# Expert outputs gathered by rank into the accumulators while the last experts run, and weighted with the activation

## The chip, the cores and the metric

One core of one Trainium2 chip. The metric is device time in microseconds (us) of one execution of the whole program. It is given as the median over runs; the profile is one more execution of the same program, with a time of its own.

## The reference

One transformer layer on 4 x 512 tokens of width 512: modulated layer norm, latent attention of 16 heads, then a mixture of experts on N = 2048 tokens. The part that the change touches, cut to its core:

```python
probs = softmax(h @ router_w.T)                     # (N, 16)
top_vals, top_idx = top_k(probs, 4)
top_vals = top_vals / max(sum(top_vals), 1e-9)
comb = zeros((N, 16)).at[arange(N)[:, None], top_idx].add(top_vals)
g = einsum('nh,ehi->eni', h, w_gate)                # I_MOE = 352
u = einsum('nh,ehi->eni', h, w_up)
y = einsum('eni,eih->enh', silu(g) * u, w_down)
routed = einsum('enh,ne->nh', y, comb)
shared = silu(h @ sh_gate) * (h @ sh_up) @ sh_down
out = x + gb * (routed + sigmoid(h @ sh_gate_w) * shared)
```

Every token has 4 of 16 experts; only those are computed.

## The kernel before

Five blocks of code, each an own list of instructions for TensorE (PE), VectorE (DVE), ScalarE (ACT), GpSimd (POOL) and SyncE (SP), with semaphores between them and a barrier of all engines between two blocks: weight setup, attention, shared experts, routed experts, combination. There is no scheduler: each engine does its list in the order in which it is written.

**Shared experts** (`shared_block`). The 1408 columns of the shared expert are done in 6 stages of 2 chunks of 128 columns (the last of 1), each stage for 4 batches of 512 tokens: 24 blocks, 44 chunks m. A chunk is an up product (24 matmuls), `activate` and `act_low` on VectorE; a block ends with a down product and `add_outputs`, which gathers it in `acc` (16 tiles of 128 tokens x 512). Weights are kept as a high and a low float32r part: VectorE makes the high one (`split_high`), GpSimd the low one (`split_low`), from one raw buffer that SyncE fills first with the gate and up part and then, once GpSimd has split that, with the down part. Between these, VectorE works out the routing: softmax, `top_four`, `members` (which expert a token has), `weights`, `take_counts`, `tile_list`, `places` (the row of each token's copy in the sorted list) and `slot_experts`. Then GpSimd scatters the token rows: `put(n)` writes the rows of token tile n // 4 for its n % 4th expert to the scratch tensor `xs`, three puts a chunk from m = 10 on. Token rows come in a ring of ROW_RING = 3 tiles. `xs` was filled with zeros during attention, by one DMA per batch.

**Routed experts** (`routed_block`). `xs` is sorted by expert, each expert padded to whole tiles of 128 rows: SLOTS_ALL = 79 slots at most, of which the last may be empty. `slots` runs `body(j, par)` for each: TensorE does up(j) (24 matmuls), turns the rows of slot j+1 (L1676), does down(j-1) (9 matmuls) and turns the activation of slot j (L1710); ScalarE does silu, the high parts and the copy of the output to `y`; VectorE multiplies (L1730) and makes the two low parts (L1723, L1735); SyncE loads the rows of slot j+3 once those of j+1 are turned (L1582) and stores output j-1 to the scratch tensor `y` (L1586). GpSimd splits the expert weights two experts ahead into three buffers (L1626, L1629): for expert e it waits until the last slot of expert e-3 is done (`slots_done`), and loads raw weights (L1611).

**Combination** (`combine_block`). For each of the 16 token tiles GpSimd gathers 4 times 128 rows of `y` by an indirect DMA (L1791), in a ring of R = 4 tiles; VectorE multiplies each by its weight and adds it to `acc` (L1802), multiplies by the gate `gb` (L1805) and adds `x1` (L1807); SyncE stores the tile. GpSimd may not gather tile i before VectorE has added the rows of tile i-4.

## Time and profile before

| | us |
|---|---|
| median of 3 runs (2288.64 to 2290.47) | 2290.11 |
| the profiled execution's own time | 2289.07 |
| its span, from the first to the last instruction | 2287.2 |
| TensorE busy over the span | 1951.1 |
| VectorE busy | 1147.5 |
| GpSimd busy | 693.7 |
| ScalarE busy | 607.2 |

TensorE is busy for 85% of the span. The granted clock is that of TensorE as a share of full speed. The share of busy time is an average over stages; what follows is read stage by stage, in the rows below.

### The profile page before, as it was taken

The numbers are of one execution on the slowest core, as the hardware profiler recorded it, in microseconds if no ns is written. First come the engines' busy times: TensorE is split into PE (matmuls) and PEld (weight loads), VectorE is DVE, ScalarE is ACT, GpSimd is POOL, SyncE is SP. The second block draws the span as 40 slices with busy tenths as digits, with TensorE's granted clock in tenths as the row PEclk, the third lists the DMA queues.
The fourth block names the chain that finished last, engine by engine and source line by source line (L and its number), as shares of the span: only waits on it lengthen the run. The fifth ranks groups of instructions, "written<-read, shape, count | busy, mean of one in ns | idle before, by whom it ended". The sixth has DMA issues, their size and how long they took to land. (4 is left out here: it accounts for less than half of the span.)

```text
span 2287.2 us, 33429 instructions
## 1 busy us (share of the span) xinstructions
PE 1951.1 (85%) x10164; PEld 1633.4 (71%) x10165; DVE 1147.5 (50%) x2620; ACT 607.2 (27%) x1444; POOL 693.7 (30%) x685
## 2 busy tenths in 40 slices
PE   6679996799968999689985999999799999999910
PEld 4357775677756777577774788888699999999900
DVE  3646665466655666456664654443422222222247
ACT  1223332333323333133331111111122322322300
POOL 1231122111131111312113125540544555550066
PEclk8889997899979999699996999999899999999955
DMA  8540012511034001431013414420444444422277
GB/s 264 194 127 28 28 39 79 155 31 32 33 105 135 29 28 39 138 96 35 28 35 135 186 56 147 152 101 5 152 155 154 151 159 154 148 83 73 76 233 238
DMA packets 128661, 242.37 MB, mean 106 GB/s; under 512 B 12377, under 2 KB 55385, under 8 KB 125870
## 3 DMA queue, kind: packets, MB, share of 16 engines
q1 hardware_dynamic: 106568, 163.40, 21.6%
q0 software_dynamic: 13296, 68.17, 8.4%
q10 hardware_dynamic: 8698, 9.51, 1.4%
q8 instruction: 59, 0.97, 0.2%
q14 instruction: 40, 0.33, 0.0%
HBM read 155.29 MB, written 85.75 MB: 105 GB/s over the span
## 5 line engine op out<-in xcount | busy, mean ns | idle before, releaser
L657 ACT ACTIVATE probs<-ps_attn,nmx 128x128 f32<-128x128 f32 (+3 forms) x256 | 135.3, 528 | 462.2 <-DVE nmx L930 460.9
L592 POOL TENSOR_TENSOR qr_lo<-qr_full,qr_hi 128x512 fp32r<-128x512 f32 x64 | 82.3, 1286 | 485.4 <-DVE qr_hi L915 485.4
L64 PE MATMUL ps_routed<-wt_hi,h_tile_hi 128*128 x632 | 211.8, 335 | 10.5 <-DVE h_tile_lo L1723 4.9
L66 PE MATMUL ps_routed<-wt_hi,h_tile_lo 128*128 x632 | 204.7, 324 | 0.0
L65 PE MATMUL ps_routed<-wt_lo,h_tile_hi 128*128 x632 | 204.6, 324 | 0.0
L906 DVE TENSOR_TENSOR pt_lo<-ps_attn,pt_hi 128x128 fp32r<-128x128 f32 (+3 forms) x256 | 123.4, 487 | 84.0 <-ACT pt_hi L651 83.9
L608 POOL TENSOR_TENSOR xt<-xt,gated 128x512 f32<-128x512 f32 x64 | 82.3, 1286 | 262.7 <-DVE gated L989 262.7
L1629 POOL TENSOR_TENSOR wt_lo<-raw,wt_hi 128x704 fp32r<-128x704 f32 (+1 forms) x105 | 156.4, 1521 | 0.0
L1730 DVE TENSOR_TENSOR act<-silu,ps_routed 128x352 f32<-128x352 f32 x79 | 41.3, 522 | 221.7 <-PE ps_routed L66 221.7
L64 PE MATMUL ps_shared<-h_hi,gu_hi 128*128 128x512 f32 x352 | 137.9, 392 | 11.6 <-POOL gu_lo L1206 11.6
L755 PE MATMUL ps_attn<-ident,probs 128*128 128x128 f32 x640 | 109.9, 277 | 43.0 <-DVE ctx_lo L906 38.6
L65 PE MATMUL ps_shared<-h_lo,gu_hi 128*128 128x512 f32 x352 | 137.7, 391 | 0.0
L66 PE MATMUL ps_shared<-h_hi,gu_lo 128*128 128x512 f32 x352 | 137.5, 391 | 0.0
L928 DVE TENSOR_REDUCE mx<-ps_attn 128x1 f32<-128x128 f32 (+3 forms) x256 | 124.0, 484 | 25.6 <-PE ps_attn L66 25.6
L64 PEld LDWEIGHTS ps_routed<-wt_hi,h_tile_hi 128*128 128x128 f32 x632 | 119.8, 190 | 19.8 <-issue 19.8
L1626 POOL CAST wt_hi<-raw 128x704 fp32r<-128x704 f32 (+1 forms) x105 | 69.0, 700 | 186.7 <-PE ps_routed L66 185.6
L755 PEld LDWEIGHTS ps_attn<-ident,probs 128*128 128x128 f32 x640 | 76.3, 141 | 62.6 <-issue 45.8
L65 PEld LDWEIGHTS ps_routed<-wt_lo,h_tile_hi 128*128 128x128 f32 x632 | 119.8, 190 | 0.0
L66 PEld LDWEIGHTS ps_routed<-wt_hi,h_tile_lo 128*128 128x128 f32 x632 | 119.6, 189 | 0.0
L1791 POOL DMA_INDIRECT yk<-scratch_y,slot x64 | 71.9, 1123 | 148.8 <-PEq L1749 129.6
L1735 DVE TENSOR_TENSOR a_lo<-ps_routed,a_hi 128x384 fp32r<-128x384 f32 x79 | 44.1, 558 | 142.9 <-ACT a_hi L1655 142.9
L64 PE MATMUL ps_attn<-kv_hi,qc_hi 128*128 128x256 f32 (+2 forms) x256 | 100.8, 394 | 15.1 <-POOL qr_lo L592 14.9
(255 smaller groups left out, 5218.0 us busy)
## 6 DMA issues: line engine op xcount, KB each, us to landing
raw<-in_w_exp POOLq DMA_DIRECT2D x14, 2176.0 KB, 9.3
head_w_in<-scratch_head_w SPq DMA_DIRECT2D x64, 384.0 KB, 3.0
scratch_xs<-zeros SPq DMA_DIRECT2D x4, 5120.0 KB, 24.3
rows_in<-scratch_xs SPq DMA_DIRECT2D x80, 256.0 KB, 2.6
scratch_y<-y SPq DMA_DIRECT2D x79, 256.0 KB, 2.0
wmod<-in_wmod ACTq DMA_DIRECT2D x6, 1024.0 KB, 7.9
scratch_head_w<-head_w SPq DMA_DIRECT2D x16, 384.0 KB, 2.6
xn<-in_x SPq DMA_DIRECT2D x5, 1024.0 KB, 6.2
```

The source lines that it names most:

```text
L64: nc.tensor.matmul(out, w_hi, x_hi, start=start, stop=False)
L65: nc.tensor.matmul(out, w_hi, x_lo, start=False, stop=False)
L66: return nc.tensor.matmul(out, w_lo, x_hi, start=False, stop=stop)
L592: nc.gpsimd.tensor_tensor(qr_lo[:, par, :], qr_full[:, :], r32(qr_hi[:, par, :]), ALU.subtract).then_inc(qr_lo_ready, 1)
L608: nc.gpsimd.tensor_tensor(xt[:, tile, :], xt[:, tile, :], gated[:, tile % 2, :], ALU.add).then_inc(x_added, 1)
L657: nc.scalar.activation(probs[:, par, i, 0:(i + 1) * P], ps[:, S0 + i, 0:(i + 1) * P], ACT.Exp, bias=nmx[:, par, i:i + 1], scale=SCALE, acc ...
L755: last = nc.tensor.transpose(ps[:, TURN[i], c * P:(c + 1) * P], probs[:, par, i, c * P:(c + 1) * P], t["ident"][:, :])
L906: nc.vector.tensor_tensor(out, bank, r32(hi), ALU.subtract).then_inc(ready, 1)
L928: nc.vector.reduce_max(mx[:, par, i:i + 1], ps[:, S0 + i, 0:(i + 1) * P], AX.X).then_inc(mx_ready, 1)
L1626: nc.gpsimd.tensor_copy(wt_hi[:, buf, cols], raw[e % 2][:, cols]).then_inc(w_hi_ready, 1)
L1629: nc.gpsimd.tensor_tensor(wt_lo[:, buf, cols], raw[e % 2][:, cols], r32(wt_hi[:, buf, cols]), ALU.subtract).then_inc(w_lo_ready, 1)
L1791: nc.gpsimd.indirect_dma_start(yk[:, i % R, k, :], None, d["y"], bass.IndirectOffsetOnAxis(ap=t["slot"][:, i, k:k + 1], axis=0)).then_inc( ...
```

## The change

1. **The gathers add, and run by rank.** A token's four experts are numbered by their order among the 16 (rank 0 is the lowest; `ranks`, `rank_slots`, table `rank_slot`). A token's expert of rank r is at most number 12 + r. So once the stores of all slots of experts 0 to 12 + r have landed (`stores_done`, a count for each of the two store semaphores), all rows of rank r are there. GpSimd, behind its last weight split, gathers the 16 tiles of rank 0, then of 1, 2 and 3. The gather is an indirect DMA with `compute_op=ALU.add` into `acc` itself. Ranks 0 to 2 wait for their stores, and ranks 1 to 3 for the rank before; rank 3 waits for all stores, with 4 semaphores in a ring.
2. **The combination block is gone.** Its two last operations (L1850, L1853) stand behind VectorE's slots; the loads of `x1` and `gb` stand behind GpSimd's last two splits, into the raw weight buffers.
3. **The weights are applied with the activation.** A row of `xs` is 528 long (XW = H + E): 512 of the token and its 16 combination weights, which are copied in by a GpSimd tensor_copy per tile before the scatter. In each slot VectorE picks the slot's expert's column (`take_weight`: two operations), and L1827 is a scalar_tensor_tensor that multiplies by it.
4. **Outputs go back into `xs`**, into columns 0 to 511 of the slot's own rows; the tensor `y` is gone. SyncE waits for `weight_ready` too before it loads new rows.
5. ROW_RING is 2 instead of 3; the identity for the routed block is loaded in the shared block, and `members` waits for it too; zeros are written in pieces of 132 instead of 128; two semaphores of the setup block stand for four.

The core of the diff:

```diff
-        ROW_RING = 3
+        ROW_RING = 2
...
+            sp.dma_start(t["ident_moe"][:, :], d["ident"]).then_inc(consts_loaded, 16)
             sp.dma_start(t["raw0"][:, :], d["w_exp"][0]).then_inc(t["raw0_loaded"], 16)
...
+                    pool.wait_ge(placed[i % ROW_RING], 16 * TOPK * (i // ROW_RING))
+                if k == 0:
+                    nc.gpsimd.tensor_copy(rows[:, i % ROW_RING, H:XW], comb[:, i, :]).then_inc(weighted, 1)
+                    pool.wait_ge(weighted, i + 1)
                 nc.gpsimd.indirect_dma_start(
                     d["xs"], bass.IndirectOffsetOnAxis(ap=t["slot"][:, i, k:k + 1], axis=0),
                     rows[:, i % ROW_RING, :], None).then_inc(placed[i % ROW_RING], 16)
...
             def members():
-                dve.wait_ge(consts_loaded, 16 * 4)
+                dve.wait_ge(consts_loaded, 16 * 5)
...
-                step(nc.vector.tensor_tensor(t["weights"][:, :, :], top[:, :, 0:TOPK],
-                                             wide(pinv[:, :], TOPK), ALU.mult))
+                step(nc.vector.tensor_tensor(comb, probs[:, :, :], member[:, :, :], ALU.mult))
+                step(nc.vector.tensor_tensor(comb, comb, wide(pinv[:, :]), ALU.mult))
+
+            def ranks():
+
+                step(nc.vector.tensor_tensor(rank, top_id[:, :, :], top_id[:, :, 0:1].to_broadcast([P, NT, TOPK]),
+                                             ALU.is_gt))
+                for k in range(1, TOPK):
+                    step(nc.vector.tensor_tensor(picked, top_id[:, :, :],
+                                                 top_id[:, :, k:k + 1].to_broadcast([P, NT, TOPK]), ALU.is_gt))
+                    step(nc.vector.tensor_tensor(rank, rank, picked, ALU.add))
...
+                nc.gpsimd.memset(t["acc"][:, :, H:XW], 0.0)
...
-                sp.dma_start(d["y"][bass.ds(j * P, P)], y[:, par, :]).then_inc(y_stored[par], 16)
+                sp.dma_start(d["xs"][bass.ds(j * P, P), 0:H], y[:, par, :]).then_inc(y_stored[par], 16)
...
                     hold(sp, turned, j + 2, passed)
+                    hold(sp, weight_ready, j + 2, passed)
...
+            def add_rows(i, rank, done):
+                nc.gpsimd.indirect_dma_start(
+                    acc[:, i, :], None, d["xs"],
+                    bass.IndirectOffsetOnAxis(ap=t["rank_slot"][:, i, rank:rank + 1], axis=0),
+                    compute_op=ALU.add).then_inc(done, 16)
+
+            for rank in range(TOPK - 1):
+
+                e = E - TOPK + rank
+                for par in range(2):
+                    count = pool.value_load(t["stores_done"][0:1, par, e:e + 1], min_val=0, max_val=SLOTS_ALL // 2 + 1)
+                    hold(pool, y_stored[par], count * 16 + SEED, passed)
+                if rank >= 1:
+                    pool.wait_ge(ranked, 16 * NT * rank)
+                for i in range(NT):
+                    add_rows(i, rank, ranked)
+            for par in range(2):
+                after(pool, y_stored[par], (LAST + 2 - par) // 2 * 16)
+            pool.wait_ge(ranked, 16 * NT * (TOPK - 1))
+            for i in range(NT):
+                if i >= R:
+                    pool.wait_ge(summed, 2 * (i - R) + 1)
+                add_rows(i, TOPK - 1, last_ranked[i % R])
...
+            def take_weight(j, par):
+                nc.vector.scalar_tensor_tensor(picked[:, par, :], ids[:, :], t["slot_expert"][:, bass.ds(j, 1)],
+                                               rows_in[:, par, H:XW], ALU.is_equal, ALU.mult).then_inc(picked_ready, 1)
+                dve.wait_ge(picked_ready, j + 1)
+                nc.vector.tensor_reduce(weight[:, par:par + 1], picked[:, par, :], AX.X, ALU.add).then_inc(weight_ready, 1)
...
-                nc.vector.tensor_tensor(act[:, 0:IM], silu[:, :], ps[:, U + 2 * par + 1, 0:IM], ALU.mult).then_inc(
-                    act_ready, 1)
+                dve.wait_ge(weight_ready, j + 1)
+                nc.vector.scalar_tensor_tensor(act[:, 0:IM], ps[:, U + 2 * par + 1, 0:IM], weight[:, par:par + 1],
+                                               silu[:, :], ALU.mult, ALU.mult).then_inc(act_ready, 1)
                 if not last:
                     h_low(j + 1, 1 - par)
+                    after(dve, act_ready, j)
+                    take_weight(j + 1, 1 - par)
...
+            dve.wait_ge(x1_loaded, 16 * 2 * B)
             for i in range(NT):
+                b = i // TT
+                dve.wait_ge(last_ranked[i % R], 16 * (i // R + 1))
+                nc.vector.tensor_tensor(acc[:, i, 0:H], acc[:, i, 0:H], gb[:, b, :], ALU.mult).then_inc(summed, 1)
+                dve.wait_ge(summed, 2 * i + 1)
+                out = x1[b // 2][:, b % 2, i % TT, :]
+                nc.vector.tensor_tensor(out, out, acc[:, i, 0:H], ALU.add).then_inc(summed, 1)
```

How the instructions stand. **GpSimd behind the split of the last expert**, before (`yk` takes the gathered rows; the row that is not a DMA is the change of block):

```order
L1626 CAST wt_hi<-raw 128x704 x3
L1626 CAST wt_hi<-raw 128x512 x3
L1629 TENSOR_TENSOR wt_lo<-raw,wt_hi 128x704 [waits wt_hi_ready] x4
L1629 TENSOR_TENSOR wt_lo<-raw,wt_hi 128x512 [waits wt_hi_ready] x3
L1495 UNCONDITIONAL_BRANCH
L1785 UNCONDITIONAL_BRANCH [waits barrier_Pool_Activation_PE_DVE_SP_gather]
L1791 DMA yk<-scratch_y,slot 128x512 x16
L1791 DMA yk<-scratch_y,slot 128x512 [waits summed]
```

and now (L1703 is `add_rows`, L1712 the read of a store count):

```order
L1698 DMA raw<-scratch_x 128x4x512
L1699 DMA gb<-scratch_mod_rows 128x512
L1712 TENSOR_LOAD stores_done
L1712 ISA x2
L74 ISA
L1712 TENSOR_LOAD stores_done [waits y_stored0]
L1712 ISA x2
L74 ISA
L1703 DMA acc<-scratch_xs,rank_slot 128x528 [waits y_stored1]
L1703 DMA acc<-scratch_xs,rank_slot 128x528 x15
L1712 TENSOR_LOAD stores_done
L1712 ISA x2
```

The gathers of a rank stand in front of the end of the slots, behind counts of landed stores, and there is no change of block ahead of them.

**VectorE in the slot loop**, one body before:

```order
L1730 TENSOR_TENSOR act<-silu,ps_routed 128x352 [waits silu_ready2,up_mm2]
L1721 REGISTER_ALU
L1723 TENSOR_TENSOR h_tile_lo<-ps_routed,h_tile_hi 128x512 [waits h_tile_hi_ready]
L1735 TENSOR_TENSOR a_lo<-ps_routed,a_hi 128x384 [waits a_hi_ready]
L1730 TENSOR_TENSOR act<-silu,ps_routed 128x352 [waits silu_ready2,up_mm2]
```

and one now:

```order
L1827 SCALAR_TENSOR_TENSOR act<-ps_routed,slot_weight,silu 128x352 [waits weight_ready,silu_ready2,up_mm2]
L1811 REGISTER_ALU
L1813 TENSOR_TENSOR h_tile_lo<-ps_routed,h_tile_hi 128x512 [waits h_tile_hi_ready]
L1603 REGISTER_ALU
L1818 ISA [waits act_ready2]
L1818 SCALAR_TENSOR_TENSOR picked<-slot_ids,slot_expert,rows_in 128x16
L1821 TENSOR_REDUCE slot_weight<-picked 128x1 [waits picked_ready]
L1834 TENSOR_TENSOR a_lo<-ps_routed,a_hi 128x384 [waits a_hi_ready]
L1827 SCALAR_TENSOR_TENSOR act<-ps_routed,slot_weight,silu 128x352 [waits weight_ready,silu_ready2,up_mm2]
```

Two small operations on 16 columns stand between the low part of the rows and that of the activation.

**SyncE at the start of the shared block**, before (`raw` is expert 0's weights, then the next stage of the shared weights):

```order
L1182 DMA h_hi<-scratch_h_hi 128x4x512
L1182 DMA h_lo<-scratch_h_lo 128x4x512
L1192 DMA token_rows<-scratch_h_rows 128x512 x3
L1193 DMA raw<-in_w_exp 128x4352
L1172 DMA raw<-in_w_sgu 128x2048 [waits w_lo_ready]
```

and now:

```order
L1188 DMA h_hi<-scratch_h_hi 128x4x512
L1188 DMA h_lo<-scratch_h_lo 128x4x512
L1198 DMA token_rows<-scratch_h_rows 128x512 x2
L1199 DMA ident_moe<-in_ident 128x128
L1200 DMA raw<-in_w_exp 128x4352
L1178 DMA raw<-in_w_sgu 128x2048 [waits w_lo_ready]
```

The identity's load, for which `members` on VectorE waits, stands behind the loads of all tokens and rows.

## Rows read from the trace of the kernel before

**Rows 1.** The page, part 2: tenths busy in 40 slices of the span.

```profile
PE   6679996799968999689985999999799999999910
...
POOL 1231122111131111312113125540544555550066
```

**Rows 2.** Groups of instructions, 2000 to 2290 us: busy us, mean ns | idle before, releasers.

```profile
L1791 POOL DMA_INDIRECT yk<-scratch_y,slot x64 | 71.9, 1123 | 148.8 <-PEq L1749 129.6 <-issue 17.4 <-DVE acc L1802 1.8
...
L1802 DVE SCALAR_TENSOR_TENSOR acc<-yk,weights,acc 128x512 f32<-128x512 f32 x64 | 48.1, 751 | 35.3 <-DMA yk<-scratch_y,slot 33.6
...
L1805 DVE TENSOR_TENSOR acc<-acc,gb 128x512 f32<-128x512 f32 x16 | 11.1, 692 | 0.6
```

**Rows 3.** Timeline of the end: start us, us, engine, line, op, idle before.

```profile
2181.30 0.60 ACT L1645 ACTIVATE y<-ps_routed 128x512 f32<-128x512 f32 x1 [3.14 <-PE ps_routed L66]
...
2185.16 1.04 POOL L1791 DMA_INDIRECT yk<-scratch_y,slot  x1 [129.62 <-PEq L1749]
...
2284.07 0.69 DVE L1807 TENSOR_TENSOR x_in<-x_in,acc 128x512 f32<-128x512 f32 x1
```

**Rows 4.** The gathers of line 1791.

```profile
DMA to landing us min/median/max: 3.8/4.8/9.0
```

**Rows 5.** DMA issues of the whole span: count, KB each, median us to landing.

```profile
scratch_xs<-zeros SPq DMA_DIRECT2D x4, 5120.0 KB, 24.3
...
rows_in<-scratch_xs SPq DMA_DIRECT2D x80, 256.0 KB, 2.6
...
scratch_y<-y SPq DMA_DIRECT2D x79, 256.0 KB, 2.0
...
token_rows<-scratch_h_rows SPq DMA_DIRECT2D x3, 256.0 KB, 11.2
```

**Rows 6.** Timeline of GpSimd, the last expert's weights.

```profile
2040.54 4.60 POOL L1626 CAST wt_hi<-raw 128x704 fp32r<-128x704 f32 x7 [19.17 <-PE ps_routed L66]
2045.11 10.44 POOL L1629 TENSOR_TENSOR wt_lo<-raw,wt_hi 128x704 fp32r<-128x704 f32 x7
```

**Rows 7.** Windows: length, busy us of each engine, TensorE's granted clock, DMA share, GB/s.

```profile
1260.00:1270.00 10.00, 10.00 (x45) 8.26 (x44) 7.92 (x57) 1.83 (x3) 2.23 (x2) 1.00 1.05 392
...
2100.00:2150.00 50.00, 49.70 (x292) 45.42 (x291) 13.59 (x23) 14.89 (x29) 0.00 (x0) 1.00 0.24 74
```

**Rows 8.** Timeline of one slot of the routed loop.

```profile
2113.74 0.52 DVE L1730 TENSOR_TENSOR act<-silu,ps_routed 128x352 f32<-128x352 f32 x1 [2.98 <-PE ps_routed L66]
...
2114.54 0.34 SPq L1582 DMA_DIRECT2D rows_in<-scratch_xs  x1
...
2114.81 0.69 DVE L1723 TENSOR_TENSOR h_tile_lo<-ps_routed,h_tile_hi 128x512 fp32r<-128x512 f32 x1 [0.54 <-ACT h_tile_hi L1639]
...
2116.07 0.49 PE L1710 MATMUL ps_routed<-ident_moe,act 128*128 128x128 f32 x3
...
2116.32 0.41 PE L64 MATMUL ps_routed<-wt_hi,h_tile_hi 128*128 x1
...
2117.21 0.35 SPq L1586 DMA_DIRECT2D scratch_y<-y  x1
```

**Rows 9.** Shared experts' start: timeline of SyncE and VectorE, then TensorE's waits.

```profile
1265.61 3.86 SPq L1192 DMA_DIRECT2D token_rows<-scratch_h_rows  x3
...
1271.67 1.80 DVE L1369 TENSOR_TENSOR chosen<-expert_ids,top_id 128x256 f32<-128x256 f32 x4
...
1285.34 0.69 DVE L1441 TENSOR_TENSOR act_full<-act_full,ps_shared 128x512 f32<-128x512 f32 x1 [4.77 <-ACT act_full L1251]
...
PE ps_shared L64 <- DVE member L1393: 2.5, 1, 2.5
```

**Rows 10.** GpSimd's timeline among the scatters: a split, and the one after it.

```profile
1377.64 1.29 POOL L1206 TENSOR_TENSOR gu_lo<-raw,gu_hi 128x512 fp32r<-128x512 f32 x1
...
1388.09 1.28 POOL L1206 TENSOR_TENSOR dn_lo<-raw,dn_hi 128x512 fp32r<-128x512 f32 x1 [4.63 <-DVE dn_hi L1337]
```

**Rows 11.** SyncE's queue after the first fill, issued at 109 us.

```profile
148.34 19.25 SPq L544 DMA_DIRECT2D head_w_in<-scratch_head_w  x3
```

156 lines of the change are left out of this document (76 added, 80 removed).

## The prediction

> **What bounds the kernel now.** I read the busy slices first. In the last two slices of 57 us TensorE is all but idle, and GpSimd is busy for six tenths of them [rows 1]: there is a tail without matmuls. The timeline of the end gives its size: ScalarE's last copy of an expert output starts at 2181.30, the first gather of the combination at 2185.16, and VectorE's last addition ends at 2284.76, 2.4 before the span's end [rows 3]. So 102 of 2287.2 us belong to the combination. Inside it GpSimd issues 64 gathers of 1.12 us on average, with some 0.3 between two [rows 2]: 64 x 1.42 = 91 us. VectorE needs 4 x 0.75 + 2 x 0.69 = 4.4 us for a tile, 70 us for 16, and waits 33.6 us for gathered rows [rows 2]. The tail is bound by the issue of gathers. Before it the routed slots are bound by TensorE: busy 49.70 of 50 us at a granted clock of 1.00, which is 2.4 GHz [rows 7]. GpSimd has nothing to do there after the last expert's split, which starts its casts at 2040.54 and ends at 2055.55 [rows 6], until 2185.16: 129.6 us of idle [rows 3].
>
> **The cover for 48 gathers.** The cast at 2040.54 waited for the last slot of expert 12 [rows 6], and that is also what rank 0 needs. So rank 0 waits for nothing once GpSimd is free. Behind the splits stand four DMA issues, which I price like a gather's, 1.1 each, so rank 0 starts at about 2060. From there to the end of the last store there are 124 us. Ranks 1 and 2 need experts 13 and 14, one slot taking about 7 us and an expert 4 or 5 slots, so they are free at about 2070 and 2105. At 1.42 us a gather, 48 take 68 us and end near 2130 (rank 2 begins at 2105). Up to 2.6 us a gather they stay hidden (124 / 48).
>
> **The new tail.** The last copy ends at 2181.90, its store lands 2.0 later [rows 5], and GpSimd waits for that itself instead of a barrier and a new block: first gather of rank 3 at 2184.3, 0.9 earlier than now. Then per tile one gather, two VectorE operations (2 x 0.69 with some 0.03 after each = 1.45 [rows 2, 3]) and one store. Which sets the pace?
> - Issue on GpSimd: 1.42, as before.
> - VectorE: 1.45. This is the low end.
> - The ring of four: landing 4.8 [rows 4], plus 0.7 for the multiplication and 0.3 for the next issue, is 5.8 for four tiles, 1.45 each; with the longest landing of 9.0, 2.5.
> - The DMA engines. At full share they moved 392 GB/s [rows 7]. A plain gather of 0.27 MB and a store of 0.26 MB take 1.35 us. No row shows a DMA that adds; it must read the accumulator as well, which I count as another 0.27 MB: 0.80 MB, 2.05 us. Two such extra passes and the slower mean of a loaded queue give 3.0, my high end.
>
> I take 2.0 a tile, nearest to the byte count. Sum: 2184.3 + 15 x 2.0 + 4.8 for the last landing + 1.4 + 2.4 = 2222.9, against 2287.2: **-64.3 us**. VectorE's 64 weighted additions (48.1 us [rows 2]) go entirely; their cover was the gathers.
>
> The Trainium skill, page "Collectives: The Full Stack", section "The bandwidth ceiling: the fold count and why AG ≠ RS ≠ AR", states that an addition in the DMA path is slower than a copy because it needs two source reads, at about half the copy's rate; no row here shows it, and by it a tile costs what I took, while the plain-copy price would end 8 us earlier. The Trainium skill, page "DMA: Bandwidth & Descriptors", section "How a descriptor splits into AXI transactions", speaks against rows of 528 elements: 2112 bytes start off a 256-byte boundary in three of four cases and fetch bytes that are not used, some 8% more by my estimate from it; that would be 0.1 us a gather, 1.7 us later in all. No row here has such a pitch.
>
> **The slot loop, 79 times.** The output's weight now comes in with the activation: a scalar_tensor_tensor instead of a tensor_tensor, 0.06 longer by 0.75 against 0.69 for 512 columns [rows 2]. It would end at 2114.32, still before VectorE's next operation at 2114.81, which waited 0.54 for ScalarE [rows 8], and TensorE needs it at 2116.07. `take_weight` follows, behind the low part of the rows, which ends at 2115.50; two operations on 16 columns, each of which I bound by 0.1 and 0.3, end by 2116.1. TensorE's next up product starts at 2116.32 and needs none of them. Behind them on VectorE stands the low part of the activation, which waits for ScalarE until after 2117. Cost 0. SyncE holds its row load from 2114.54 to about 2116.1, and behind that the store, issued at 2117.21 [rows 8]: still in time. The rows are needed two slots later, and landed 2.6 after issue [rows 5]. If VectorE's slack of about 1 us were gone, each slot would pay the excess.
>
> **The shared block.** `members` started at 1271.67 [rows 9] and now waits for the identity, issued behind two row loads at about 1268.5; those landed 11.2 after issue [rows 5], so it is free near 1279, 7 us late. Seven small steps of the ranks and one more for the weights add about 2.6. VectorE had 4.77 us of idle before its operation at 1285.34, but TensorE already waited 2.5 for the counts at 1297 [rows 9]. Stepping through VectorE's list with these durations, the counts come 0.5 to 2 us later: I take +1. If the identity lands 5 us later still, +6. The added steps in `slot_experts` and `rank_slots` (some 17 of 0.2 to 0.3) lie in the idle times after them: 0.
>
> GpSimd's scatters: with two row buffers instead of three a new tile's rows, loaded only after the last scatter of the one before, are waited for: about 3 us, 14 times, over 22 chunks. The splits for the next stage stand in the same queue. The one that ended at 1378.93 frees the raw buffer, and the part loaded into it is split from 1388.09, after 4.63 us of waiting for VectorE [rows 10]; one 3 us wait ahead of it leaves 1 to 2 us. Cost 0, and if it fails, VectorE waits and TensorE hardly does.
>
> **The rest.** One memset of 16 x 16 columns between the blocks: +0.2. Fills in pieces of 528 bytes instead of 512 landed in 24.3 us [rows 5]; the next DMA on that queue is issued at 148.34 [rows 11], 15 us after the fill of 109 us: 0 up to 60% more. The x1 and gate loads move beside the slots, where the engines move 74 GB/s [rows 7]: 0.
>
> **Sum.** -64.3 + 1.0 + 0.2 = -63.1. The profiled execution took 2289.07, 1.9 more than its span and 1.0 less than the median; 2290.11 - 63.1 = **2227.0 us**. A difference under 0.2%, 4.6 us, can't be told from none.
>
> **The rivals.**
> 1. *The adding costs the DMA engines nothing to speak of*: pace 1.45, landing 3.8, 9 us earlier: 2218. For it, plain gathers kept 1.42 beside other traffic; against it, the accumulator must be read. 0.2.
> 2. *The gathers disturb the slots*: row loads come late, or VectorE's two operations push the low part. 18 slots from 2060 on by 0.5 us give 2236; 79 slots by 0.3 give 2251. Against it, the slack above. 0.15.
> 3. *The added gather costs between 2.6 and 3.4 us*: the first 48 are no longer hidden; at 3.0 the end is 2060 + 192 + 8.6 plus 1.2, which is 2262, so 2265 in the median. 0.10.
> 4. *Slower than before*: the adding gather costs over 3.4 us. Then GpSimd's queue of 64 from 2060 sets the end: (2287 - 2060 - 9 - 1) / 64 = 3.4 is the point. At 4.0 the end is 2326, 2329 in the median. For it, only that no row shows an adding DMA; against it, it is three times the plain one. 0.06.
> 5. *The ranks don't run ahead*: were their waits met only by the last store, all 64 would stand behind 2184: 2184 + 64 x 2.0 + 9, some 2324. Each rank waits for the count of its own expert, and stores land in order of slots, so 0.02.
>
> **Chances.** The forecast has 0.47, rival 1 0.2, 2 0.15, 3 0.10, 4 and 5 0.08. Faster by over 0.2%: 0.92; slower: 0.07; the same: 0.01. The range goes from rival 1's end with no cost in the shared block (2217) to pace 3.0 with a landing of 9.0 and 5 in the shared block (2184.3 + 45 + 9 + 3.8 + 5.2 + 2.9 = 2250), with 2 at each side for the spread of runs: 2215 to 2252. It leaves out rivals 3 to 5.
>
> **What would show it.** Right: one group of 64 gathers, 48 of them between 2060 and 2150; the first of the last 16 about 2184; a pace of 2.0 with VectorE waiting for the DMA; TensorE still over 99% busy in the slots; a wait of `members` for the identity near 7 us. Wrong: gaps before TensorE's up products, GpSimd's rank 2 still issuing at 2184, or more than 2.6 us from one gather to the next.

## The result, and the profile after

The changed kernel takes 2260.72 us (median of 4 runs, 2256.41 to 2262.48) against 2289.38 before: a ratio of 0.987, 95% interval 0.9855 to 0.9889. It is 29 us faster where 62 to 63 were forecast, and 2260.72 lies above the range of 2215 to 2252. The profiled execution took 2256.41 with a span of 2254.4; the span before was 2287.2, so the traces differ by 32.8 where the sum said 63.1. 30.3 us are missing, and all but 0.4 of them can be placed between landmarks of the two traces.

First the steps that the forecast named. Groups of GpSimd and VectorE in the changed kernel, from 1600 us on (busy us, mean ns, then idle before and its releaser):

```profile
L1703 POOL DMA_INDIRECT acc<-scratch_xs,rank_slot x64 | 100.5, 1570 | 60.6 <-DMA scratch_xs<-y 28.0 <-issue 17.1 <-DMA acc<-scratch_xs,rank_slot 13.6
...
L1818 DVE SCALAR_TENSOR_TENSOR picked<-slot_ids,slot_expert,rows_in 128x16 f32<-128x16 f32 x79 | 66.3, 840 | 0.0
L1827 DVE SCALAR_TENSOR_TENSOR act<-ps_routed,slot_weight,silu 128x352 f32<-128x352 f32 x79 | 46.1, 584 | 220.4 <-PE ps_routed L68 220.4
L1834 DVE TENSOR_TENSOR a_lo<-ps_routed,a_hi 128x384 fp32r<-128x384 f32 x79 | 43.9, 556 | 93.8 <-ACT a_hi L1746 93.8
L1821 DVE TENSOR_REDUCE slot_weight<-picked 128x1 f32<-128x16 f32 x79 | 13.4, 170 | 2.7
```

There is one group of 64 gathers, as forecast. The activation is 584 ns long where it was 522, as forecast. But L1818, the first of `take_weight`'s two operations, has a mean of 840 ns. It is the smallest data operation of the slot, 16 columns. The view of its tile tells what the mean hides:

```profile
L1818 DVE SCALAR_TENSOR_TENSOR picked<-slot_ids,slot_expert,rows_in x79: 221/226/8865, 1639.2 to 2199.9; 128x16 f32<-128x16 f32 x79
```

Half of the 79 last 0.226 us or less, and one lasts 8.865. The timelines of VectorE and GpSimd around it:

```profile
1723.84 0.69 DVE L1813 TENSOR_TENSOR h_tile_lo<-ps_routed,h_tile_hi 128x512 fp32r<-128x512 f32 x1 [0.48 <-ACT h_tile_hi L1730]
1724.45 8.87 DVE L1818 SCALAR_TENSOR_TENSOR picked<-slot_ids,slot_expert,rows_in 128x16 f32<-128x16 f32 x1
1733.35 0.17 DVE L1821 TENSOR_REDUCE slot_weight<-picked 128x1 f32<-128x16 f32 x1
1733.44 0.55 DVE L1834 TENSOR_TENSOR a_lo<-ps_routed,a_hi 128x384 fp32r<-128x384 f32 x1
1733.90 0.57 DVE L1827 SCALAR_TENSOR_TENSOR act<-ps_routed,slot_weight,silu 128x352 f32<-128x352 f32 x1
```

```profile
1718.27 4.60 POOL L1688 CAST wt_hi<-raw 128x704 fp32r<-128x704 f32 x7 [18.77 <-PE ps_routed L68]
1722.84 10.44 POOL L1691 TENSOR_TENSOR wt_lo<-raw,wt_hi 128x704 fp32r<-128x704 f32 x7
```

The long pick ends at 1733.32. GpSimd's row of seven subtractions, one after the other from 1722.84, ends at 1733.28. Behind the pick on VectorE stands the low part of the activation, a_lo, and TensorE's down products need that. The row on TensorE's waits from 1640 to 2060 us shows that they waited for it twice:

```profile
PE ps_routed L66 <- DVE a_lo L1834: 8.4, 2, 4.2
```

A wait of 4.2 us is not the whole price of a long pick, which made its pair of slots 6.8 us longer. Behind each of the two waits TensorE's granted clock was 0.50, which is 1.2 GHz, for some 6.8 us, where it had been 1.00 while TensorE worked; the second such stretch begins at 1921.2. The window, with its length, each engine's busy time, TensorE's granted clock (0.50), the DMA share and GB/s:

```profile
1733.40:1740.20 6.80, 6.06 (x17) 5.09 (x18) 2.54 (x7) 1.09 (x2) 0.56 (x1) 0.50 0.84 279
```

The down products behind the wait follow one another every 0.43 us, where it was 0.23 to 0.24 a slot earlier. So of the 13.6 us that the two pairs lost, 8.4 are waits, and I put the other 5.2 down to the lower clock.

Most picks that met a subtraction got off lightly. Laid against the single subtractions, 27 of the 79 picks started while one ran, and together they lasted 48 us longer than undisturbed. Each ended 0.03 to 0.04 us behind the end of a subtraction: 12 at the first end, 12 at the second, one at the fourth, and the two long ones at the seventh, the last of the row. Outside the two pairs no slot ahead of the gathers is longer than 7.6 us. A pick that got in at the first end, and the subtraction that it met:

```profile
1689.37 0.57 DVE L1818 SCALAR_TENSOR_TENSOR picked<-slot_ids,slot_expert,rows_in 128x16 f32<-128x16 f32 x1
1688.20 1.71 POOL L1691 TENSOR_TENSOR wt_lo<-raw,wt_hi 128x704 fp32r<-128x704 f32 x1
```

That subtraction ended at 1689.91, and six more followed it at once. The runs do not show why one pick gets in at the first end and another only at the last.

Now the landmarks (start of an operation, before, then after):

| Landmark | before | after | lost to here beyond the forecast |
|---|---|---|---|
| x1 store of the last batch | 1225.36 | 1228.65 | 3.3 |
| memset behind the shared block | 1623.10 | 1629.76 | 5.7 |
| cast of expert 3, end of expert 0 | 1676.40 | 1683.63 | 6.0 |
| cast of expert 15, end of expert 12 | 2040.54 | 2066.20 | 24.5 |
| first gather of rank 3 (2184.3 forecast) | | 2214.11 | 28.6 |
| end of the span (2222.9 and 1.2 forecast) | 2287.2 | 2254.4 | 30.3 |

The third column is the delay of the changed kernel less the +1.0 of the shared block and the +0.2 of the memset that the forecast had. Three fifths, 18.4 us, went between 1684 and 2066. There two pairs of slots take 20.7 us each where most take 13.9 (the starts of the activation at 1722.78 and 1733.90 are 11.12 apart): 13.6 us. The remaining 4.8 are mostly a steady loss: a pair took 13.76 before.

Last the stretch beside the gathers, and the tail. Windows, with the length, each engine's busy time, TensorE's granted clock, the DMA share and GB/s:

```profile
2085.00:2120.00 35.00, 34.62 (x204) 31.67 (x203) 10.92 (x26) 10.59 (x21) 24.85 (x16) 1.00 1.08 262
2155.00:2190.00 35.00, 33.40 (x195) 30.27 (x195) 10.73 (x25) 10.20 (x20) 24.66 (x16) 1.00 0.96 194
2214.00:2254.00 40.00, 0.00 (x0) 0.00 (x0) 22.16 (x32) 0.00 (x0) 26.31 (x16) 0.51 0.94 213
```

GpSimd's timeline at the starts of rank 0, 1 and 3, then VectorE's last tile:

```profile
2085.02 1.68 POOL L1703 DMA_INDIRECT acc<-scratch_xs,rank_slot  x1 [0.95 <-issue]
...
2121.72 1.54 POOL L1703 DMA_INDIRECT acc<-scratch_xs,rank_slot  x1 [7.28 <-DMA acc<-scratch_xs,rank_slot]
...
2214.11 1.54 POOL L1703 DMA_INDIRECT acc<-scratch_xs,rank_slot  x1 [27.66 <-DMA scratch_xs<-y]
2215.96 1.54 POOL L1703 DMA_INDIRECT acc<-scratch_xs,rank_slot  x1 [0.30 <-issue]
```

```profile
2250.54 0.69 DVE L1850 TENSOR_TENSOR acc<-acc,gb 128x512 f32<-128x512 f32 x1 [0.70 <-DMA acc<-scratch_xs,rank_slot]
2251.27 0.69 DVE L1853 TENSOR_TENSOR raw<-raw,acc 128x512 f32<-128x512 f32 x1
```

The overlap works as forecast: three ranks are gathered beside the slots, 25 us late like everything by then, and GpSimd still sat idle for 27.66 us before rank 3. The tail from there is 40.3 us against 38.6 forecast. But while they run, the DMA engines are at a share of 0.96 to 1.08 and move only 194 to 262 GB/s (a share of 0.24 at 74 GB/s there before [rows 7]).

### The profile page after: what moved, and what is told of

Its sections match the earlier page's. It is cut to its first block and busy times, and to the rows that moved or that the text cites. A ratio compares the mean times of both kernels' runs of the same rounds, so it can differ in the third digit from the quotient of the medians.

```text
span 2254.4 us, 33827 instructions
## 1 busy us (share of the span) xinstructions
PE 1965.4 (87%) x10164; PEld 1644.0 (73%) x10165; DVE 1179.7 (52%) x2740; ACT 607.3 (27%) x1444; POOL 732.2 (32%) x711
## 5 line engine op out<-in xcount | busy, mean ns | idle before, releaser
L1827 DVE SCALAR_TENSOR_TENSOR act<-ps_routed,slot_weight,silu 128x352 f32<-128x352 f32 x79 | 46.1, 584 | 220.4 <-PE ps_routed L68 220.4
L1703 POOL DMA_INDIRECT acc<-scratch_xs,rank_slot x64 | 100.5, 1570 | 60.6 <-DMA scratch_xs<-y 28.0
L653 ACT ACTIVATE pt_hi<-ps_attn 128x128 fp32r<-128x128 f32 (+3 forms) x256 | 107.7, 432 | 14.2 <-PE ps_attn L757 14.2
## 6 DMA issues: line engine op xcount, KB each, us to landing
scratch_xs<-zeros SPq DMA_DIRECT2D x4, 5280.0 KB, 37.3
```

Of the source, the lines that this page charges most:

```text
L653: nc.scalar.activation(pt_hi[:, 0:i + 1, i * P:(i + 1) * P], ps[:, TURN[i], 0:(i + 1) * P].rearrange("p (k q) -> p k q", q=P), ACT.Copy).t ...
L1703: nc.gpsimd.indirect_dma_start(acc[:, i, :], None, d["xs"], bass.IndirectOffsetOnAxis(ap=t["rank_slot"][:, i, rank:rank + 1], axis=0), com ...
```

## The experiments

Two theories stood against each other for the long picks. **Theory 1:** the pick waits because both its data inputs lie in SBUF (the memory of the tiles), as GpSimd's subtraction's do, and not one of them in PSUM (the memory of TensorE's products, `ps`). **Theory 2:** any further operation of VectorE at that point would wait.

The trace of before shows the first at work in another stage: the low part of the shared experts' activation, two inputs in SBUF, beside GpSimd's split.

```profile
1292.16 1.56 DVE L1446 TENSOR_TENSOR act_lo<-act_full,act_hi 128x512 fp32r<-128x512 f32 x1 [0.36 <-ACT act_hi L1256]
...
1291.88 1.29 POOL L1206 TENSOR_TENSOR gu_lo<-raw,gu_hi 128x512 fp32r<-128x512 f32 x1 [2.02 <-DVE gu_hi L1337]
...
L1446 DVE TENSOR_TENSOR act_lo<-act_full,act_hi x44: 684/1548/2017, 1265.0 to 1616.8; 128x512 fp32r<-128x512 f32 x44
```

Its shortest execution is 0.68 us and its median 1.55.

### The same small operation in the kernel before

Neither run has anything of the change but this operation.

```diff
                 if not last:
+                    dve.wait_ge(h_hi_ready, j + 2)
+                    nc.vector.scalar_tensor_tensor(picked[:, par, :], ident[:, 0:E], ident[:, 2 * E:2 * E + 1],
+                                                   ident[:, E:2 * E], ALU.is_equal, ALU.mult)
                     h_low(j + 1, 1 - par)
```

> The kernel before, with one operation more on VectorE in each slot, ahead of h_low: 128 x 16, both data inputs in SBUF (columns of the identity), its output read by nobody. Theory 1 (the inputs): it waits out GpSimd's subtractions as the changed kernel's pick does; of its 78 executions the sum is over 40 us where 78 x 0.23 = 18 would be undisturbed, single ones last 4 to 9 us, and the kernel before becomes 5 to 20 us slower (ratio 1.002 to 1.009). Rival (what holds the pick is something of the changed kernel, such as its dynamic column of slot_expert or its transfers): all 78 stay under 0.4 us and the ratio is within 0.2% of 1.

The second run reads `ps[:, T, 0:E]` in place of `ident[:, E:2 * E]`.

> The same as the run before it, but the second data input is 16 columns of PSUM bank T, at the same place and of the same size. Theory 1 (the inputs): no execution over 0.5 us and a ratio within 0.2% of 1. Theory 2 (the place in VectorE's order): waits of the same length and the same loss as with both inputs in SBUF.

With both inputs in SBUF: 2312.35 us against 2287.97, a ratio of 1.0105 (1.0088 to 1.0122). With one in PSUM: 2287.49, a ratio of 0.9996 (0.9987 to 1.0006). The tile's row in the first, then in the second:

```profile
L1735 DVE SCALAR_TENSOR_TENSOR picked<-ident_moe x78: 233/236/9651, 1641.9 to 2195.0; 128x16 f32<-128x16 f32 x78
```

```profile
L1735 DVE SCALAR_TENSOR_TENSOR picked<-ident_moe,ps_routed x78: 229/230/233, 1641.2 to 2169.7; 128x16 f32<-128x16 f32 x78
```

This decides between the theories: the same operation at the same place costs 24 us or nothing, by where its second input lies. The loss was larger than I had bounded it. Here too one pick alone lasted through a whole row of subtractions; of the 29 that started in one, 16 got in at its end.

### The pick left out

`take_weight` and its waits are gone and every weight is 1; the weighted activation stays.

```diff
                     h_low(j + 1, 1 - par)
-                    after(dve, act_ready, j)
-                    take_weight(j + 1, 1 - par)
```

> The changed kernel without take_weight: every routed row is weighted by 1, the choice of the weight by the slot's expert is left out; the weighted activation stays. Both theories on the long waits expect the two slow pairs of slots to be gone (-14 us or more). It tells where the other part goes, a pair of slots at 13.92 us where it was 13.76 before (some 6 us over 79 slots): if VectorE's two operations and their waits make it, the pairs fall back to 13.76 to 13.80 and the time is 2238 to 2242; if the weighted activation (584 ns in place of 522 ns) or the wider rows (528 columns loaded in place of 512) make it, the pairs stay at 13.9 and the time is 2244 to 2247.

2241.03 us, a ratio of 0.9796 (0.978 to 0.9813): all long slots are gone, and the pairs are still 13.90 us. So the picks cost 19.7 us of the median, or 18.3 if each kernel is set against the kernel before that was measured beside it. The time is 3 us under what was expected for pairs of 13.9. The steady loss is not the picks'.

### A gap between GpSimd's subtractions

```diff
                     pool.wait_ge(w_hi_ready, len(ODD) + (e - 1) * len(PIECES) + i + 1)
+                    pool.wait_ge(w_lo_ready, e * len(PIECES) + i)
```

> The changed kernel, but GpSimd waits before each of the seven subtractions of an expert until its own previous one is complete. In the changed kernel one pick lasted 8.87 us and ended when a run of seven subtractions (10.44 us together, 1.49 each) ended. Theory 1a: VectorE gets in only when GpSimd's unit falls idle, and between instructions that follow one another at once it doesn't; with a gap between them no pick lasts over 1.6 us, the slow pairs of 20.7 us go, the time is 2244 to 2250. Theory 1b: VectorE loses every contest as long as GpSimd has work at hand, gap or not; then picks of 4 to 9 us stay, and the time stays at 2256 to 2263.

2241.47 us, a ratio of 0.9796 (0.9779 to 0.9812). The pick still has both inputs in SBUF, but:

```profile
L1819 DVE SCALAR_TENSOR_TENSOR picked<-slot_ids,slot_expert,rows_in x79: 222/226/1508, 1635.8 to 2184.4; 128x16 f32<-128x16 f32 x79
```

The longest pick is 1.51 us and ended with the subtraction that it met, which took 1.66. 29 picks started in a subtraction, and all 29 ended with it. So a gap lets VectorE in every time. Theory 1a said more, that VectorE doesn't get in between instructions that follow one another at once. That is not so: in the changed kernel 12 of 27 did, at the first end, and 5 more at the second with others still to come. Without a gap the number of subtractions that a pick waits for differs from pick to pick, from one to seven. One line of waits gives back as much as leaving the pick out.

### One input of the pick in PSUM, three tries

The first try had TensorE copy the 16 weight columns to PSUM bank A in each slot, behind the transposes of the rows, and put the pick ahead of the activation:

```diff
+                    if not first:
+                        pe.wait_ge(a_lo_ready, j)
+                    nc.tensor.matmul(ps[:, A, NI * P:NI * P + E], ident[:, :], rows_in[:, 1 - par, H:XW], start=True,
+                                     stop=True).then_inc(weights_in, 1)
```

> The changed kernel, but the 16 weight columns of a slot's rows reach VectorE through PSUM (TensorE multiplies them by the identity, beside bank A's transposes), and take_weight stands ahead of the activation. Theory 1, the inputs: the operation that picks the weight waits whenever GpSimd runs its subtractions because both of its data inputs lie in SBUF; with one of them in PSUM all 79 take under 0.4 us (8.87, 8.83 and 4.21 us now at worst), the two pairs of slots that took 20.7 us take 13.9, and the time falls by 14 to 16 us, to 2244 to 2248. Theory 2, the place: anything with two more operations of VectorE at this point of the slot is held, by its dynamic column of slot_expert or by instruction issue; then waits of 8 us stay, wherever the operand lies, and the time stays within 3 us of 2260.

All picks took 0.23 us, and the time was 2316.72 us, a ratio of 1.0136 (1.0119 to 1.0153): 56 us slower than the changed kernel, with pairs of 15.8 us. The activation now waited for the pick, the pick for TensorE (3.94 us in the slot below), and TensorE for the activation. In one slot the activation ended at 1803.45, the transposes of it began at 1804.41, and the next up product came only at 1805.83, after 0.93 us of idle whose cause stays open. The try moved a loss and says nothing of what the long picks cost.

The second try does the opposite: not the weights but the numbers that they are compared with go to PSUM, once, in bank A. TensorE writes that bank soon after the activation, so the pick had to go behind a_lo.

```diff
-                nc.vector.scalar_tensor_tensor(picked[:, par, :], ids[:, :], t["slot_expert"]
+                nc.vector.scalar_tensor_tensor(picked[:, par, :], ids_ps, t["slot_expert"]
...
                     a_lo_ready, 1)
+                if not last:
+                    after(dve, act_ready, j + 1)
+                    take_weight(j + 1, 1 - par)
```

> The changed kernel with two edits to take_weight: the experts' numbers that it compares are copied once into 16 free columns of PSUM bank A, so that each pick has one data input in PSUM and one in SBUF, and it stands behind a_lo and not ahead of it. No work is added on TensorE (which had made the first try of this slower) and the activation waits for nothing new. Theory 1 (two SBUF inputs are what waits): no pick over 0.4 us, slow pairs gone, pairs of 13.90 us as without the pick, 2240 to 2243. Rival: slow pairs stay and the time is within 3 us of 2260.

2258.48 us, a ratio of 0.987 (0.9854 to 0.9887): as the rival had it, though every pick took 0.23 us. Single slots of 8.1 to 9.3 us had come in place of the two long pairs. The waits of TensorE from 1640 to 2060, and the landing of the row loads there:

```profile
PE ps_routed L1768 <- DMA rows_in<-scratch_xs: 5.5, 7, 1.2
...
DMA to landing us min/median/max: 2.6/3.0/10.3
```

SyncE loads rows into a buffer only when the pick has read it. The load was issued 4.8 us behind the activation's start (median) where it was 2.4 in the changed kernel. It landed after up to 10.3 us beside the transfer of an expert's weights (2176 KB), and TensorE waited. The 5.5 us of this row are a part of what the slots lost; 9.9 us stand as "issue" ahead of the up products (time for which the profile names no other cause), where the changed kernel has 4.5, and their cause is not shown. One wait was traded for another.

The third try keeps the pick where the change has it and puts the numbers in free columns of the up halves' banks, which TensorE leaves alone at that moment:

```diff
+        ids_ps = [ps[:, U + 2 * par + 1, IM:IM + E] for par in range(2)]
...
-                nc.vector.scalar_tensor_tensor(picked[:, par, :], ids[:, :], t["slot_expert"]
+                nc.vector.scalar_tensor_tensor(picked[:, par, :], ids_ps[1 - par], t["slot_expert"]
```

> The changed kernel with one edit: the experts' numbers that the pick compares with lie in PSUM (copied once into 16 free columns of the up halves' banks) and take_weight stays exactly where the change put it, so that the row loads are let go as early as there. The earlier try with the pick behind a_lo had no long pick but let go the row load some 2.5 us later, and it then met the transfer of an expert's weights (10.1 us to landing, TensorE waited for rows 7 times). Theory 1 (two SBUF inputs): all picks 0.23 us, no slot over 8 us ahead of 2060, a pair 13.90 to 13.92, time 2239 to 2243. Rival (the row load is late anyway, by the pick's place among the waits): slots of 8 to 9.5 us stay and the time is 2254 to 2262.

2239.72 us, a ratio of 0.978 (0.9763 to 0.9796). No pick is over 0.228 us, no slot over 7.4 us ahead of the gathers, and pairs are 13.91. The row loads are issued 2.4 us behind the activation again, and TensorE never waits for rows. Theory 1 holds, and this is the repair.

### The steady loss

Weight applied with the copy of y out of PSUM, on the second of the three tries:

```diff
+                nc.vector.tensor_tensor(act[:, 0:IM], silu[:, :], ps[:, U + 2 * par + 1, 0:IM], ALU.mult).then_inc(
+                    act_ready, 1)
...
+                nc.scalar.activation(y[:, par, :], ps[:, Y + par, :], ACT.Copy, scale=weight[:, par:par + 1]).then_inc(
+                    y_ready, 1)
```

> The run before it, but the weight is applied by ScalarE as the scale of the copy that moves y out of PSUM, and the activation is the plain product of the kernel before (522 ns in place of 584 ns). If the longer activation is what made a pair of slots 13.90 us where it was 13.76, the pairs fall back to 13.76 to 13.80 and the time is 5 to 6 us under that of the run before it. If the wider rows or something else of the loop make it, pairs and time stay within 1 us of that run.

2256.36 us, a ratio of 0.9854 (0.9838 to 0.9871), within the scatter of the run before it, whose late row loads it shares. Undisturbed pairs fell from 13.90 to 13.84 only.

The tiles of the slots at multiples of 64 bytes, by the order in which the program allocates them, on the third try:

```diff
-        weight = sb("slot_weight", [P, 2])
+        weight = sb("slot_weight", [P, 10])
```

> The run before it, with slot_weight allocated 32 bytes longer per partition, so that h_tile_hi, h_tile_lo, act, a_hi and a_lo start at a multiple of 64 bytes, as in the kernel before; in the changed kernel they start 32 bytes off. It asks what makes the even slot 6.75 us where it was 6.68 (TensorE's products follow one another every 0.162 us, 0.160 before, at the same granted clock of 1.00). If the start of the stationary operand's tile is the cause: even slots 6.68 to 6.70, and 3 to 5 us less than the run before it. If not (the rows' transfers, the wider rows): even slots stay at 6.74 to 6.75 and the time within 1.5 us of that run.

2239.63 us, a ratio of 0.9782 (0.9766 to 0.9798), the same as without. In the trace the even slots fell from 6.75 to between 6.70 and 6.72 (6.69 or 6.70 in the kernel before), and from the first activation to the last there are 543.4 us where there were 546.3: a part of the cause, smaller than the 3 to 5 us that were expected and than the scatter of the medians.

### The shared block

On the third try, the identity is loaded ahead of the other constants.

```diff
             load(0)
+            sp.dma_start(t["ident_moe"][:, :], d["ident"]).then_inc(consts_loaded, 16)
...
-            sp.dma_start(t["ident_moe"][:, :], d["ident"]).then_inc(consts_loaded, 16)
             sp.dma_start(t["raw0"][:, :], d["w_exp"][0]).then_inc(t["raw0_loaded"], 16)
```

> The kernel whose pick compares with numbers in PSUM (median 2239.7, GpSimd's memset at the end of the shared block 6.4 us later after the start than in the kernel before when the attention block's loss is counted, some 3.3 without it), with the load of the identity moved ahead of the other constants, so that members no longer waits 8.1 us for it. If that wait is what the shared block lost beyond the forecast: no wait of VectorE for a constant over 1 us, the distance from the last x1 store to that memset shrinks by 2.5 to 3.3 us, and the time is 2236 to 2238. If the longer row scatters or the added counting steps make it: the distance shrinks by under 1 us and the time stays within 1 us of 2239.7.

2237.93 us, a ratio of 0.9776 (0.9759 to 0.9792). In the changed kernel the waits of VectorE in this block held the first row below; it is gone here. TensorE waits for the counts again, as before the change [rows 9]:

```profile
DVE chosen L1380 <- DMA ident_moe<-in_ident: 8.1, 1, 8.1
```

```profile
PE ps_shared L66 <- DVE member L1421: 2.5, 1, 2.5
```

From the last x1 store to the memset there were 397.7 us before, 401.1 after, and 397.8 with this edit. The wait for the identity, with what followed from it, is the whole loss of the block. One thing that followed: from 1296.5 to 1303.3 us TensorE's granted clock was 0.50 in the changed kernel, and 1.00 in the kernel before and with this edit. The gain in the median, 1.8 us, is within the scatter; the distance in the trace is not.

### The fill of xs

```diff
-ZW = XW // KC
+ZW = XW // 3
```

(with 3 pieces in place of KC in the fill's pattern)

> The changed kernel with the fill of xs in pieces of 704 bytes (3 to a row) where it was 528 bytes (4 to a row). In the changed kernel a fill landed after 37.3 us (24.3 before, with pieces of 512 bytes), and the attention block's last store of x1 came 3.3 us later. If the fill's packets make that delay: the fill lands in 24 to 32 us and the last x1 store comes 1.5 to 3.3 us earlier, 2257 to 2259. If the granted clock made it (0.60 in 120 to 140 us where it was 0.68 before) and the fill has no part: the fill lands earlier, the x1 store within 0.5 us of 1228.65, and the time stays within 1 us of 2260.7.

The fill landed after 26.7 us where it was 37.3, and the last x1 store came at 1226.88 instead of 1228.65. The time was 2253.96 us (2241.07 to 2257.19; ratio 0.9829, 0.9795 to 0.9863). Its profiled execution had two long pairs and took 2254.21; the one of 2241.07 has no trace, but it is where the kernels without long picks lie. More telling are the other traces: in the kernels with the narrow fill (landing 35.2 to 37.3 us) the store came anywhere from 1221.67 to 1229.29, in three with the fill of before (24.2, 24.3) at 1225.36, 1226.05 and 1226.74. TensorE's granted clock from 120 to 140 us was 0.77 in the earliest and 0.58 in the latest two, but also 0.58 in one with the store at 1225.73, so it does not explain the order. The 3.3 us there are no more than this scatter between executions, and neither the fill nor the change is shown to have a part.

### The price of the add, and of the overlap

```diff
-                    bass.IndirectOffsetOnAxis(ap=t["rank_slot"][:, i, rank:rank + 1], axis=0),
-                    compute_op=ALU.add).then_inc(done, 16)
+                    bass.IndirectOffsetOnAxis(ap=t["rank_slot"][:, i, rank:rank + 1], axis=0)).then_inc(done, 16)
```

> The changed kernel with gathers that write over acc where they added to it: the sums over the ranks and the shared expert are left out, the traffic is not. It prices the add. In the tail the rank-3 gathers follow one another every 2.10 us, land 4.8 to 7.4 us after issue and keep the DMA engines at a share of 0.94 at 213 GB/s. If the add costs in the engines and in GpSimd's issue, GpSimd's part of a gather falls from 1.54 us to the 0.96 us of the kernel before, the pace to 1.3 to 1.6 us, and the time by 8 to 12 us in the tail and 1 to 3 us beside the last slots, to 2246 to 2252. If only the rows' number counts, pace and time stay.

2252.77 us (2247.95 to 2256.92), a ratio of 0.985 (0.9833 to 0.9867), with three long picks in its trace instead of two. GpSimd's part and the windows, to be read against the changed kernel's:

```profile
L1703 POOL DMA_INDIRECT acc<-scratch_xs,rank_slot x64 | 63.6, 994 | 88.3 <-DMA scratch_xs<-y 57.9 <-issue 23.0 <-DVE acc L1849 3.7
...
2085.00:2120.00 35.00, 34.67 (x205) 31.81 (x204) 10.75 (x25) 10.21 (x20) 23.35 (x26) 1.00 0.93 315
2213.00:2245.00 32.00, 0.00 (x0) 0.00 (x0) 21.68 (x32) 0.00 (x0) 17.94 (x16) 0.53 0.83 266
```

Without the add a gather takes GpSimd 0.99 us instead of 1.57, the pace of the tail, by VectorE's first and last multiplication, is 1.71 instead of 2.10, the tail 33.1 us instead of 40.3, and the slots beside the gathers are undisturbed (7.15 and 6.75). The add costs both. The pace is above the 1.3 to 1.6 us that were expected: a plain gather was dearer, and the add cheaper, than I had counted.

The other end: all ranks held until the last store.

```diff
-                    count = pool.value_load(t["stores_done"][0:1, par, e:e + 1], min_val=0, max_val=SLOTS_ALL // 2 + 1)
-                    hold(pool, y_stored[par], count * 16 + SEED, passed)
+                    after(pool, y_stored[par], (LAST + 2 - par) // 2 * 16)
```

> The changed kernel with the gathers of ranks 0 to 2 held until all stores of y have landed, as rank 3 is. It undoes the overlap and prices it. The last slots are then undisturbed: slots of 7.4 to 7.85 us between 2085 and 2190 go back to 7.15 and 6.75, the first gather comes about 2.5 us earlier, at 2211.5. Then 48 gathers at 1.84 to 2.1 us each and two landings of 5 to 7 us between ranks stand ahead of rank 3: +98 to +115 us, 2352 to 2372. If instead the DMA engines take gathers with an add at the pace of plain ones (1.25 us, when nothing else is moved), +70 us, 2325 to 2335.

2348.54 us, a ratio of 1.0253 (1.0236 to 1.027). The first gather starts at 2208.31 and the first of rank 3 at 2311.12, 102.8 us for 48 gathers with three landings; the last slots are undisturbed. The overlap is worth 88 us, a little less than expected, and without it the change would have been a loss of 59.

### All together

The early identity, the pick with its numbers in PSUM, the weight in the copy of y (with a column of slot_weight for each slot, so that nothing waits for reuse), and tiles at multiples of 64 bytes, which that wider tile brings along:

```diff
-        weight = sb("slot_weight", [P, 2])
+        weight = sb("slot_weight", [P, SLOTS_ALL + 1])
...
-                nc.vector.tensor_reduce(weight[:, par:par + 1], picked
+                nc.vector.tensor_reduce(weight[:, bass.ds(j, 1)], picked
...
+                nc.scalar.activation(y[:, par, :], ps[:, Y + par, :], ACT.Copy, scale=weight[:, bass.ds(j, 1)]).then_inc(
+                    y_ready, 1)
```

> The run before it, with the weight applied as the scale of ScalarE's copy of y and not in the activation (slot_weight keeps a column for each slot, so that nothing waits for its reuse), and with the tiles of the slots at multiples of 64 bytes. If the longer activation made the odd slots longer and the 32 bytes part of the even ones: odd slots 7.05 to 7.10, even ones 6.70 to 6.72, pairs 13.76 to 13.81, and 3 to 5 us less than the run before it, 2232 to 2235. If neither: the pairs stay at 13.90 and the time within 1 us of it.

2235.90 us (2230.38 to 2238.68), a ratio of 0.9762 (0.9745 to 0.9779) to the kernel before. It is 53 us under the kernel before and 25 under the changed one, but only 2.0 under the one with the early identity, within their scatter, where 3 to 5 were expected. Undisturbed odd slots are 7.02 to 7.09, even ones 6.70 to 6.72, pairs 13.79. What TensorE waited for "issue" ahead of the up products, from 1622 to 2000 us, in the changed kernel and here:

```profile
PE ps_routed L66 <- issue: 3.6, 17, 0.3
```

```profile
PE ps_routed L66 <- issue: 0.2, 1, 0.2
```

That wait is behind the transposes of the activation, at the head of the loop. An activation longer by 0.06 us ends it later by as much, which fits the two rows but was not tried by itself. From 13.91 a pair falls to 13.86 with the tiles moved and to 13.79 with the weight in the copy too, against 13.76 in the kernel before. So of the steady loss of 0.15 us a pair the activation has 0.07 or so, the 32 bytes 0.05, and 0.03 stay open. These shares rest on the slots of single traces, as the medians differ by less than their scatter.

## Why the prediction was right or wrong

**The step that failed** is "The slot loop, 79 times": "two operations on 16 columns, each of which I bound by 0.1 and 0.3 ... Cost 0". The low bound was right, the high one was a duration of an undisturbed operation and left out who else uses the memory: the pick's two inputs lie in SBUF, and GpSimd was splitting the next expert's weights beside it. I took my example slot from 2113 us [rows 8], a stretch in which GpSimd is idle. One row on act_lo in the shared block, 0.68 to 2.02 us, would have said so. The two operations cost 13.6 us of slots in the profiled execution, which was the fastest of its four, and 19 to 21 in the median (19.3 with gaps, 19.7 with the pick out, 21.0 with one input in PSUM; 18.3 to 21.0 if each is set against the kernel before measured beside it). Two or three picks lasted through a whole row of subtractions in each of the four traces that have this part unchanged; which ones do, nothing here foretells.

The Trainium skill, page "SBUF — State Buffer", section "Who interferes with whom", states that a VectorE instruction with two SBUF inputs contends with a GpSimd instruction that reads SBUF, and its section "Summary: rules for kernel authors" that the second one to issue is blocked until the first finishes. The trace agrees on who contends: up to 8.87 us with two SBUF inputs, at most 0.23 with one. It agrees that a held pick ends with an instruction of GpSimd, 27 of 27. It differs on which: 15 of the 27 stayed blocked past the end of the instruction that they met, two of them to the end of the seventh; only with a gap between the subtractions was it the first for all. The measurement decides.

**The activation** in the same part: +0.06 was right, "still before VectorE's next operation ... cost 0" was wrong by about 0.07 us a pair, some 3 us in all. The slack that was missing seems to be TensorE's behind the transposes of the activation, not VectorE's.

**The tail** came out nearly, in part by luck. In the terms of the sum, 15 issues were 1.95 us apart for 2.0, the last landing was 7.2 for 4.8, and the two operations and the end took 3.9 for 3.8: 40.3 us for 38.6. By VectorE's multiplications the pace was 2.10, and VectorE waited 20.6 us for the DMA, as the signs had it. But a plain gather with its store was counted at 1.35 us and paced at 1.71, and the add was counted at 0.70 and cost 0.39. The two errors nearly cancel. Whether the add costs because the accumulator is read, no row shows: 213 GB/s over 40 us is the gathers and stores alone. Rival 1 fell with it: the add is not free, 1.71 against 2.10.

**The cover for 48 gathers** held, with three sizes off: they ran from 2085.0 to 2186.5, where the signs had 2060 to 2150. Rank 0 started 18.8 us after the cast of expert 15 (2066.20 to 2085.02) where 19.5 were taken. The gathers cost 1.84 each where 1.42 were taken, the landing between ranks 0 and 1 was another 7.28, and GpSimd had 27.66 us to spare. TensorE was busy for 98.9% and 95.4% of the two windows beside them, where the sign was over 99%. Rivals 3, 4 and 5 fell, rival 5 by an experiment that makes it true: +88 us. "The rest ... 0" beside the slots was wrong by 2.5 to 2.7 us: between 2133 and 2191 eight slots took 58.4 us where 55.7 are four undisturbed pairs, with the DMA engines full. It is undone by the plain gather.

**Rival 2**, with 0.15, is the one that came nearest: it named VectorE's two operations as what hurts the slots, and its 2251 for 79 slots is in the order of what happened. Its mechanism for VectorE, "two operations push the low part", is right as to the engine, but it was the low part of the activation that was late, and that one operation may last 8.87 us is not in it.

**The shared block**: "members is free near 1279, 7 us late" was 8.1 us at 1283, and "+1" was 3.3 to 3.4 us. The term was mis-sized, inside the bound of 6. The scatters with two row buffers cost nothing, as forecast.

**The fills**: landing 37.3 us, inside "up to 60% more", and no cost, as forecast. The attention block's 3.3 us are scatter that the forecast could not hold; in some traces it goes the other way by 3.7.

Sum of the misses: 13.6 for the picks, 6.2 for the steady loss over all slots, 2.7 beside the gathers, 1.7 in the tail, 2.4 in the shared block, and 3.3 of scatter, 29.9 of the 30.3. The last 0.4 I can't place.

## What to carry to other kernels

Before an operation is priced at its undisturbed length, look where its inputs lie and what GpSimd does at the time: a tiny operation with two SBUF inputs can last as long as GpSimd's longest unbroken run. That need not happen often to cost: 2 of 79 picks made the loss, and the mean of 840 ns or the median of 226 tells neither how often nor how long. Put one input in PSUM, or a wait between GpSimd's instructions. And count the clock: a wait of 4.2 us of TensorE cost 6.8. And take the example slot from a stretch in which every engine has its usual work.

When a step is moved off a contended place, look at what it releases: the pick behind a_lo was free and cost as much as before, because a row load then went out later and met a transfer of 2176 KB.

## What the runs showed of the hardware

- A VectorE operation of 128 x 16 with two SBUF inputs lasted up to 10.41 us (with the fill in pieces of 704; 8.87 in the changed kernel) beside back-to-back subtractions of GpSimd, each of 1.25 to 1.73 us, and always ended with one of them, but not always with the first; with a gap after each of these it lasted 1.51 at most and ended with the first; with one input in PSUM it lasted 0.23.
- Behind a wait of 4.2 us TensorE's granted clock was 0.50 for some 6.8 us, twice in the changed kernel.
- Executions of the kernel with the fill in pieces of 704 bytes, whose picks are those of the changed kernel, took from 2241 to 2257 us. The traces of kernels with this part unchanged held two or three long pairs; that the fast execution had none is likely and not shown.
- An indirect gather of 0.27 MB that adds takes GpSimd 1.54 to 1.87 us to issue and was finished every 2.10 us, with the DMA engines at a share of 0.94 and 213 GB/s; one that writes takes 0.94 to 1.29 and 1.71, at 0.83 and 266 GB/s, in a tail that also stores the output.
- A fill of 5120 KB in pieces of 512 bytes landed in 24.2 to 24.3 us; one of 5280 KB in 35.2 to 37.3 with pieces of 528, and in 26.7 with pieces of 704.
- Even slots took 6.75 us where the tiles of the slot start 32 bytes off a multiple of 64, by the order of the allocations, and 6.70 to 6.72 where they do not, at a granted clock of 1.00. One allocation was changed for it, in one pair of traces; the last run, which moves the tiles too, agrees.
